# Layer 3's affinities in a pair of neighbouring PSUM banks, with one mask add over both, and new turns

## The chip, the cores and the metric

The kernel runs on the 8 cores of one Trainium2 chip. Each core takes 8 of the 64 samples and runs the same program on its own data, and no core talks to another. The metric is the device time of the slowest core in microseconds (us).

## What is computed

A chain of four layers over x of 64 samples x 64 rows x 256 columns, all in float32. The first selects columns (a score per column, a threshold at the median key, a mask that scales what is kept). The second and third are attention layers with layer norms that are scaled and shifted per sample. The last, layer 3, is a graph attention over the first 20 rows of each sample, in two directions d, each with 16 heads of width 16. It is the one that the edited code lines belong to:

```python
kv = self_feat[:, :ng]
qh = (self_feat @ Wq.T + bq).reshape(B, N, H, dh)
kh = (kv @ Wk.T + bk).reshape(B, ng, H, dh)
aff = jnp.einsum('bnhd,bmhd->bnhm', qh, kh) * (1.0 / np.sqrt(dh))
mask = cond_adj[:, :, None, :] > 0
aff = jnp.where(mask, aff, NEG) + label_bias[:, :, None, :]
w = jax.nn.softmax(aff, axis=-1)
out_t = jnp.einsum('bnhm,bmf->bnhf', w, kv)
out = jnp.einsum('bnhf,hgf->bnhg', out_t, Wout) + bout.reshape(H, F // H)
...
output = output + _gat_attention(self_feat, cond, vb, Wq[d], bq[d], Wk[d], bk[d], Wout[d], bout[d])
...
return exp_v + relu(output)
```

## The kernel before

A core's 512 rows are cut into two groups of four samples, group 0 and group 1, of two tiles of 128 rows each. Every engine has one queue. Its code is written as generators ("streams"): one for each group, a few for shared work (the selection of columns, rows made from the condition, clears, the adjacency mask), and each `yield` ends a step. A string per engine, `ORDER`, says from which stream the next step comes: "0" and "1" are the groups, "p" and "q" the selection, "a" the side work, "i" the clears, "j" the adjacency. So the order of the rows in a queue is written out by hand, and only waits on semaphores move them in time.

Each group has four PSUM banks, A to D, allocated as two pairs of neighbours, (A, B) and (C, D). In layer 3 the key projection (line 814) writes bank B, and VectorE spreads the keys from there into block form (`kbd3`, line 1179). Per unit u (tile t = u // 2, direction d = u % 2) TensorE writes the affinities of the even heads' rows into B and of the others into D (`affinities`, lines 842 to 848). VectorE adds the mask `tmask`, one instruction for each bank (line 1212), takes the maximum (line 1216); POOL adds the negated maximum (line 375), ScalarE takes the exponent (line 526), TensorE turns the tile in bank A (`turn3`, line 858), ScalarE copies it out (line 529), TensorE weighs the values (`weigh3`, line 872) into bank C, and VectorE divides (`divide`, lines 1188 and 1191). The values (`values`, line 829) are made in C too and moved out by ScalarE (line 519). TensorE's affinities of unit u + 1 wait until unit u's masked sums are written (`l3_z`).

In layer 1, VectorE spreads the keys into blocks (line 1052, two rows per step, two steps per group) and then takes maxima (line 1061) and differences (line 1066) for four units per group. Between them it has the adjacency stream: line 989 multiplies the int32 adjacency by a row of weights (`adjw`), and line 992 counts. ScalarE clears two large tiles per layer, `vbd` and `vbd3` (line 405), into which POOL then writes slots (lines 300 and 306). POOL adds the output bias to the residual (`x1b`, line 329), makes the summed row `bout` (line 311) and the product `outb_row` (line 314), and later `h1b`, the sum of the first residual and a row from `sample_rows` (line 334), once per tile and group. VectorE's line 1084 uses the same residual and another row of `sample_rows`. That tensor comes back by DMA from `kept`, to which SyncE writes `side_rows` when ScalarE's line 413 is done.

Of the kernel before, what the change touches and what calls it, by code (L numbers as in the profile page):

```python
# [10 lines left out]
H, D = 16, 16  # L11
KC = C // P
# [32 lines left out]
    "act": "ippa0i1a0i0a10101001101a01a0a010a1110i1000100101001101001a100010010101110111010111",  # L45
    "pool": "i00i1ia1a010ai001110001001i0110101010010110a011a11",
    "pe": "pqppqqappqqpqpqa0a01000a111100a010101101001001a101a101011000010100a0010111010010100100010011010011a1111000a10111110110a11",
    "dve": "ppqppqqpqpqa0a0101a10j0a00011011101001011011ja0011000101j1001000100000101010110111100j110101010a11100001111110011",
# [40 lines left out]
def build(nc, a, out):  # L89
    ctx = ExitStack()  # L90
    with ctx:
# [294 lines left out]
        def _(act):  # L386
# [39 lines left out]
            def group(g):  # L426
# [90 lines left out]
                for h in range(HQ):  # L517
                    at = slice(KEY * h, KEY * h + NG)
                    i = act.activation(vbd3[g][at, :, :, :, h, 0:D].rearrange("p b d q e -> p (b d) q e"),  # L519
                                       C_[at].rearrange("p (x q e) -> p x q e", q=HQ, e=D), ACT.Copy)  # L520
# [13 lines left out]
        def _(pe):  # L534
# [132 lines left out]
            def group(g):  # L667
# [145 lines left out]
                for d in range(2):  # L813
                    i = project_t(B_[:, d * KC * GB * NG:(d + 1) * KC * GB * NG], f"L3k{d}", lambda k: sft_b[:, k, :, 0:NG], GB * NG)
# [6 lines left out]
                def values():  # L821
                    o = WEIGHTS.index("L3o0")
                    for b in range(GB):
                        for d in range(2):
                            for k in range(KC):
                                for h in range(HQ):
                                    heads = w[:, o + d, k, :].rearrange("p (q h e) -> p q h e", h=HQ, e=D)[:, :, h, :]
                                    at = (b * 2 + d) * HQ * D
                                    i = pe.matmul(C_[KEY * h:KEY * h + NG, at:at + HQ * D], sft_b[:, k, b, 0:NG], heads,  # L829
# [3 lines left out]
                def affinities(u):  # L833
# [6 lines left out]
                    for c in range(KC):  # L840
                        for b in range(2):
                            for r, bk_ in enumerate((B_, D_)):
# [18 lines left out]
                def weigh3(u):  # L861
# [6 lines left out]
                    for j in range(4):  # L868
                        q = (j % 2) * 2 + j // 2
                        for b in range(2):  # L870
                            at = q * HQ * (D + 1)
                            i = pe.matmul(C_[64 * b:64 * b + 64, at:at + HQ * (D + 1)], p3t[g][:, u % 2, j, 64 * b:64 * b + 64],  # L872
# [20 lines left out]
        def _(dve):  # L893
# [134 lines left out]
            def group(g):  # L1028
# [145 lines left out]
                for d in range(2):  # L1174
                    if d == 1:
                        yield
                    for k in range(KC):
                        at = (d * KC + k) * GB * NG
                        i = dve.scalar_tensor_tensor(kbd3[g][:, d, k].rearrange("p h b j -> p h (b j)"), bc(B_[:, at:at + GB * NG], 1, HR),
# [4 lines left out]
                def divide(u):  # L1184
                    t, d = u // 2, u % 2
                    dve.wait_ge(s["l3_av", g], u + 1)
                    o = C_[:, 0:H * (D + 1)].rearrange("p (h d) -> p h d", h=H)
# [12 lines left out]
                for u in range(4):  # L1200
# [9 lines left out]
                    for r, bk_ in enumerate((B_, D_)):  # L1210
                        at = d * KC * HR * NG
                        i = dve.tensor_tensor(zz[:, r, :, 0:NG], bk_[:, at:at + KC * HR * NG].rearrange("p (h j) -> p h j", j=NG),  # L1212
                                              bc(tmask[:, d, tile0 + t, :], 1, KC * HR), ALU.add)
                    i.then_inc(s["l3_z", g], 1)
# [74 lines left out]
```

## Time and profile before

| what | value |
|---|---|
| median of the timed runs | 142.02 us (2 runs, 141.84 and 142.19) |
| profiled execution, its own time | 137.68 us |
| its span, slowest core (core 7) | 135.9 us |
| spans of the other cores | 133.5 to 134.3 us |
| busy: TensorE, weight load, VectorE | 110.1 us (81%), 86.3 us (64%), 101.3 us (75%) |
| busy: ScalarE, POOL | 58.9 us (43%), 45.7 us (34%) |
| chain that ended last | TensorE 44%, DMA 16%, issue 14%, VectorE 12%, ScalarE 7%, POOL 4% |

The span runs from the first to the last instruction of a core; the profiled execution's own time has 1.8 us more around it. PE is TensorE, DVE VectorE, ACT ScalarE, SP SyncE. A row's bracket says how long the engine had been idle ahead of it and what ended the wait. Instructions of one kind that follow one another are merged into one row with their count. The trace is that of core 7 unless another is named.

### The profile page before, as it was taken

Reading aid. Unit: us, or ns where it says so; the run is one execution under the profiler, and the core shown is the slowest. Engines: PE = TensorE matmul, PEld = TensorE weight load, DVE = VectorE, ACT = ScalarE, POOL = GpSimd, SP = SyncE. Lnnn points to the kernel's source line nnn. Section 1 sums busy time; section 2 is a strip of 40 time slices with the busy share of each in tenths; the row PEclk is TensorE's granted clock in tenths of the full one; section 3 lists DMA queues with packets and bytes.
Section 4 is the critical chain, followed back from the end, with each engine's and each line's share of the span. In section 5 each row is a group of like instructions: output and inputs, shape, how many; then the busy total and the mean of one; then the engine's idle time right before and its main releaser. Section 6 shows DMA issues by size and latency. Waiting matters only on the chain.

```text
span 135.9 us, 3196 instructions; the slowest of 8 cores (133.5 to 135.9 us)
## 1 busy us (share of the span) xinstructions
PE 110.1 (81%) x1268; PEld 86.3 (64%) x1268; DVE 101.3 (75%) x253; ACT 58.9 (43%) x118; POOL 45.7 (34%) x62
## 2 busy tenths in 40 slices
PE   0579995999999999625999777999997899877740
PEld 0578673577876787403787546868886698766520
DVE  0129899989989998868987769887977327568863
ACT  3920002449275894801124508131477434583430
POOL 6000006790000002534448823495015552227230
PEclk9999965589999999996589999999999999999996
DMA  2999999995289300000000000000000000001011
GB/s 76 210 302 282 308 286 259 218 405 236 24 175 211 72 0 2 5 0 0 0 0 0 0 2 0 7 0 0 0 5 0 5 0 0 5 5 39 7 53 62
DMA packets 4879, 11.08 MB, mean 82 GB/s; under 512 B 504, under 2 KB 3448, under 8 KB 4480
## 3 DMA queue, kind: packets, MB, share of 16 engines
q1 hardware_dynamic: 4304, 10.50, 28.4%
q10 hardware_dynamic: 560, 0.38, 1.4%
q8 instruction: 10, 0.16, 0.5%
q14 instruction: 5, 0.04, 0.1%
HBM read 10.33 MB, written 0.55 MB: 80 GB/s over the span
## 4 chain that ended last, share of the span: by engine, by line
PE 44%; DMA 16%; issue 14%; DVE 12%; ACT 7%; POOL 4%; SPq 0%; ACTq 0%; POOLq 0%; DVEq 0%
PE bank L541 15%; DMA sample_rows<-kept 7%; DMA x<-in_x 5%; PE bank L549 4%; DMA kept<-side_rows 4%; PE bank L556 3%; PE bank L829 3%; PE bank L608 3%; PE bank L577 3%; ACT vbd L519 2%; POOL rstd L321 2%; PE bank L845 2%; PE bank L569 2%; POOL x L334 2%; PE bank L872 1%
## 5 line engine op out<-in xcount | busy, mean ns | idle before, releaser
L541 PE MATMUL bank<-ht,w 128*128 128x256 f32 x48 | 14.8, 467 | 1.0 <-ACT ht L467 0.9
L321 POOL TENSOR_TENSOR rstd<-mv,neg_half 128x2 f32<-128x2 f32 x8 | 5.8, 731 | 26.3 <-DVE mv L1010 22.5
L541 PEld LDWEIGHTS bank<-ht,w 128*128 128x128 f32 x48 | 10.7, 235 | 4.5 <-ACT ht L467 1.5
L375 POOL TENSOR_TENSOR z<-z,max 128x320 f32<-128x320 f32 x8 | 5.8, 726 | 17.6 <-DVE max L1216 17.4
L334 POOL TENSOR_TENSOR x<-h,sample_rows 128x256 f32<-128x256 f32 x4 | 2.9, 726 | 25.6 <-DVE h L1077 25.6
L541 PE MATMUL bank<-orow,w 128*128 128x80 f32 (+1 forms) x64 | 11.1, 329 | 0.0
L541 PEld LDWEIGHTS bank<-orow,w 128*128 128x128 f32 x64 | 9.4, 191 | 0.8 <-ACT orow L504 0.2
L577 PE MATMUL bank<-ident,z 128*128 128x128 f32 x24 | 4.7, 321 | 6.1 <-DVE z L1016 6.1
L556 PE MATMUL bank<-w,ht 128*128 128x256 f32 x32 | 8.4, 417 | 0.0
L598 PE MATMUL bank<-small,x 128*128 128x2 f32 x16 | 3.7, 351 | 5.9 <-DMA x<-in_x 5.9
L577 PEld LDWEIGHTS bank<-ident,z 128*128 128x128 f32 x24 | 3.1, 157 | 7.7 <-DVE z L1016 7.1
L556 PEld LDWEIGHTS bank<-w,ht 128*128 128x128 f32 x32 | 6.7, 215 | 1.3 <-issue 0.2
L598 PEld LDWEIGHTS bank<-small,x 128*128 128x128 f32 x16 | 3.6, 327 | 5.9 <-DMA small<-in_small 4.7
L872 PE MATMUL bank<-vbd,probt 128*64 128x68 f32 x128 | 5.3, 228 | 1.6 <-ACT probt L529 1.6
L512 ACT ACTIVATE prob<-bank,q0b 128x256 f32<-128x256 f32 x8 | 3.3, 468 | 7.0 <-PE bank L541 7.0
L858 PE MATMUL bank<-ident,z 128*128 128x128 f32 x32 | 5.0, 285 | 1.7 <-ACT z L526 1.5
L405 ACT ACTIVATE vbd<-neg_half 128x1088 f32<-128x1088 f32 (+1 forms) x4 | 6.3, 1564 | 0.0
L529 ACT ACTIVATE probt<-bank 128x512 f32<-128x512 f32 x8 | 4.7, 597 | 3.6 <-PE bank L858 3.6
L1016 DVE TENSOR_SCALAR z<-x,mv,rstd 128x256 f32<-128x256 f32 x12 | 4.4, 409 | 2.4 <-POOL rstd L321 2.4
L1212 DVE TENSOR_TENSOR z<-bank,tmask 128x160 f32<-128x160 f32 x16 | 4.4, 317 | 2.3 <-PE bank L845 2.3
L872 PEld LDWEIGHTS bank<-vbd,probt 128*64 128x64 f32 x128 | 4.3, 136 | 2.8 <-ACT probt L529 2.3
L519 ACT ACTIVATE vbd<-bank 20x512 f32<-20x512 f32 x8 | 4.8, 606 | 2.4 <-PE bank L829 2.3
(168 smaller groups left out, 287.7 us busy)
## 6 DMA issues: line engine op xcount, KB each, us to landing
w<-in_w SPq DMA_DIRECT2D x2, 1024.0 KB, 14.9
w<-in_w SPq DMA_DIRECT2D x1, 1792.0 KB, 26.2
sample_rows<-kept SPq DMA_DIRECT2D x2, 768.0 KB, 8.6
rowvec<-in_rowvec SPq DMA_DIRECT2D x1, 902.0 KB, 13.1
adj<-in_adj SPq DMA_DIRECT2D x1, 880.0 KB, 22.9
first_w<-in_first_w SPq DMA_DIRECT2D x1, 768.0 KB, 16.0
first_w<-in_first_w SPq DMA_DIRECT2D x1, 512.0 KB, 7.3
cond_row<-in_cond SPq DMA_DIRECT2D x2, 256.0 KB, 19.1
```

Source lines behind the costliest of these rows:

```text
L321: pool.tensor_tensor(rstd[g][:], mv[g][:, :, 1], neg_half[:], ALU.pow).then_inc(s[name + "_rs", g], 1)
L334: pool.tensor_tensor(h1b[g][:, t], h1[g][:, t], bias1_row[:, TG * g + t], ALU.add).then_inc(s[f"l1_hb{t}", g], 1)
L375: pool.tensor_tensor(zz, zz, bc(max3[g][:, u % 2, :], 2, NG), ALU.add).then_inc(s["l3_sub", g], 1)
L405: act.activation(whole, neg_half[:, 0:1].to_broadcast([P, 2176 if tile is vbd3 else 1088]), ACT.Copy, scale=0.0).then_inc(s[cleared, g], 1)
L519: i = act.activation(vbd3[g][at, :, :, :, h, 0:D].rearrange("p b d q e -> p (b d) q e"), C_[at].rearrange("p (x q e) -> p x q e", q=HQ, e= ...
L541: i = pe.matmul(dst[:, mh * n:(mh + 1) * n], W(name, k, mh * P, mh * P + P), rhs(k), start=(k == 0), stop=(k == KC - 1))
L549: i = pe.matmul(dst[:, 0:C], src[:, k, t * P:(t + 1) * P], W(name, k), start=(k == 0), stop=(k == KC - 1))
L556: i = pe.matmul(dst[:, t * C:(t + 1) * C], src[:, k, t * P:(t + 1) * P], W(name, k), start=(k == 0), stop=(k == KC - 1))
L577: i = pe.transpose(dst[:, i_ * P:(i_ + 1) * P], src[:, i_, j * P:(j + 1) * P], ident[:])
L598: i = pe.matmul(B_[:, at:at + 2], x[g][:, t, k * P:(k + 1) * P], mean_of, start=True, stop=True)
L858: i = pe.transpose(A_[:, j * P:(j + 1) * P], zz[:, j * P:(j + 1) * P], ident[:])
L872: i = pe.matmul(C_[64 * b:64 * b + 64, at:at + HQ * (D + 1)], p3t[g][:, u % 2, j, 64 * b:64 * b + 64], vbd3[g][:, 2 * t + b, d, q].rearran ...
```

## The change

In layer 3 the affinities go to banks C and D, which are neighbours, and the key projection goes to C with them. Values and outputs go to B. The mask add is then one instruction over both banks of the pair, 128 x 2 x 8 x 20, with the mask repeated over both. `both` is the pair (C, D), a name that layer 2 already uses. The four strings of `ORDER` are new.

```diff
-    "pool": "i00i1ia1a010ai001110001001i0110101010010110a011a11",
+    "pool": "i00ii1i1aa100i0a0111000100a101a1010101010011001111",
...
             for h in range(HQ):
                 at = slice(KEY * h, KEY * h + NG)
                 i = act.activation(vbd3[g][at, :, :, :, h, 0:D].rearrange("p b d q e -> p (b d) q e"),
-                                   C_[at].rearrange("p (x q e) -> p x q e", q=HQ, e=D), ACT.Copy)
+                                   B_[at].rearrange("p (x q e) -> p x q e", q=HQ, e=D), ACT.Copy)
...
-                    i = project_t(B_[:, d * KC * GB * NG:(d + 1) * KC * GB * NG], f"L3k{d}", lambda k: sft_b[:, k, :, 0:NG], GB * NG)
+                    i = project_t(C_[:, d * KC * GB * NG:(d + 1) * KC * GB * NG], f"L3k{d}", lambda k: sft_b[:, k, :, 0:NG], GB * NG)
...
-                                    i = pe.matmul(C_[KEY * h:KEY * h + NG, at:at + HQ * D], sft_b[:, k, b, 0:NG], heads,
+                                    i = pe.matmul(B_[KEY * h:KEY * h + NG, at:at + HQ * D], sft_b[:, k, b, 0:NG], heads,
...
-                            for r, bk_ in enumerate((B_, D_)):
+                            for r, bk_ in enumerate((C_, D_)):
...
-                            i = pe.matmul(C_[64 * b:64 * b + 64, at:at + HQ * (D + 1)], p3t[g][:, u % 2, j, 64 * b:64 * b + 64],
+                            i = pe.matmul(B_[64 * b:64 * b + 64, at:at + HQ * (D + 1)], p3t[g][:, u % 2, j, 64 * b:64 * b + 64],
...
-                        i = dve.scalar_tensor_tensor(kbd3[g][:, d, k].rearrange("p h b j -> p h (b j)"), bc(B_[:, at:at + GB * NG], 1, HR),
+                        i = dve.scalar_tensor_tensor(kbd3[g][:, d, k].rearrange("p h b j -> p h (b j)"), bc(C_[:, at:at + GB * NG], 1, HR),
...
-                    o = C_[:, 0:H * (D + 1)].rearrange("p (h d) -> p h d", h=H)
+                    o = B_[:, 0:H * (D + 1)].rearrange("p (h d) -> p h d", h=H)
...
-                    for r, bk_ in enumerate((B_, D_)):
-                        at = d * KC * HR * NG
-                        i = dve.tensor_tensor(zz[:, r, :, 0:NG], bk_[:, at:at + KC * HR * NG].rearrange("p (h j) -> p h j", j=NG),
-                                              bc(tmask[:, d, tile0 + t, :], 1, KC * HR), ALU.add)
-                    i.then_inc(s["l3_z", g], 1)
+                    affinity = both[:, :, d * KC * HR * NG:(d + 1) * KC * HR * NG].rearrange("p r (h j) -> p r h j", j=NG)
+                    mask = bc(bc(tmask[:, d, tile0 + t, :], 1, KC * HR), 1, 2)
+                    dve.tensor_tensor(zz[:, :, :, 0:NG], affinity, mask, ALU.add).then_inc(s["l3_z", g], 1)
```

The strings move steps on every engine. In ScalarE's queue the two clears of `vbd3` (line 405) come directly behind group 1's `ht` (line 422), and the first query copy (line 435) behind them. In TensorE's queue group 1's key and query projections of layer 1 come before group 0's values, and in layer 2 group 1's transposes (line 577) before group 0's values. At three places the order of rows reads as follows; `bank00` is the pair (A, B) of group 0, `bank01` its pair (C, D), `bank10` and `bank11` are those of group 1.

VectorE, layer 1, from the block form of the keys (`kbd0` of group 0, `kbd1` of group 1) to the first maxima (`nmax10`, group 0), before:

```order
L1052 SCALAR_TENSOR_TENSOR kbd0<-bank01,small 128x4x128 x2
L989 TENSOR_TENSOR adjw<-adj,rowvec 128x1760
L1052 SCALAR_TENSOR_TENSOR kbd0<-bank01,small 128x4x128 x2
L970 TENSOR_SCALAR bv1<-small 128x2
L971 TENSOR_SCALAR q0b<-small 128x2
L972 TENSOR_SCALAR q0b<-small 128x2
L1061 TENSOR_REDUCE nmax10<-bank00 128x8
L1066 TENSOR_TENSOR prob0<-bank00,nmax10 128x512
L1061 TENSOR_REDUCE nmax10<-bank00 128x8
L1052 SCALAR_TENSOR_TENSOR kbd1<-bank11,small 128x4x128 x4
L1066 TENSOR_TENSOR prob0<-bank00,nmax10 128x512
```

The same stretch of VectorE's queue in the changed kernel:

```order
L1052 SCALAR_TENSOR_TENSOR kbd0<-bank01,small 128x4x128 x4
L1052 SCALAR_TENSOR_TENSOR kbd1<-bank11,small 128x4x128 x2
L989 TENSOR_TENSOR adjw<-adj,rowvec 128x1760
L1052 SCALAR_TENSOR_TENSOR kbd1<-bank11,small 128x4x128 x2
L1061 TENSOR_REDUCE nmax10<-bank00 128x8
L970 TENSOR_SCALAR bv1<-small 128x2
L971 TENSOR_SCALAR q0b<-small 128x2
L972 TENSOR_SCALAR q0b<-small 128x2
L1066 TENSOR_TENSOR prob0<-bank00,nmax10 128x512
L1061 TENSOR_REDUCE nmax10<-bank00 128x8
L1066 TENSOR_TENSOR prob0<-bank00,nmax10 128x512
```

All four key steps now come ahead of the first maximum, and `adjw` stands behind three of them.

POOL, from the reciprocal root of group 1's first norm (`rstd1`) to `h1b` of the first tiles (`x0` and `x1` are `h1b` of groups 0 and 1, `vbd1` and `vbd30` the slots of `vbd` and `vbd3`), difference:

```order
 L321 TENSOR_TENSOR rstd1<-mv1,neg_half 128x2
-L300 TENSOR_SCALAR vbd1<-small 128x64
+L306 COPY vbd30<-small 128x128
+L329 TENSOR_TENSOR x1b1<-x11,rowvec 128x512
 L311 TENSOR_TENSOR bout<-rowvec 128x256
-L329 TENSOR_TENSOR x1b1<-x11,rowvec 128x512
 L314 TENSOR_TENSOR outb_row<-cond_row,rowvec 128x1024
-L334 TENSOR_TENSOR x0<-h10,sample_rows 128x256
 L334 TENSOR_TENSOR x1<-h11,sample_rows 128x256
-L334 TENSOR_TENSOR x0<-h10,sample_rows 128x256
-L306 COPY vbd30<-small 128x128
+L334 TENSOR_TENSOR x0<-h10,sample_rows 128x256 x2
```

The copy into `vbd30`, which waits for ScalarE's first clear of `vbd3`, now stands ahead of `x1b1`, `bout` and `outb_row`; and group 1's `h1b` of the first tile stands ahead of group 0's.

VectorE, layer 3, group 1's last unit and the divides behind it (`z31`, `max31`, `rec31` are group 1's, `rec30` and `att10` group 0's), before:

```order
L1212 TENSOR_TENSOR z31<-bank10,tmask 128x8x20
L1212 TENSOR_TENSOR z31<-bank11,tmask 128x8x20
L1216 TENSOR_REDUCE max31<-z31 128x16
L1188 RECIPROCAL rec31<-bank11 128x16
L1191 TENSOR_TENSOR z1<-bank11,rec31 128x256
L1188 RECIPROCAL rec30<-bank01 128x16
L1191 TENSOR_TENSOR att10<-bank01,rec30 128x256
```

And in the changed kernel:

```order
L1212 TENSOR_TENSOR z31<-bank11,tmask 128x16x20
L1214 TENSOR_REDUCE max31<-z31 128x16
L1188 RECIPROCAL rec30<-bank00 128x16
L1191 TENSOR_TENSOR att10<-bank00,rec30 128x256
L1188 RECIPROCAL rec31<-bank10 128x16
L1191 TENSOR_TENSOR z1<-bank10,rec31 128x256
```

Two adds have become one over the pair, and the divide of group 0's last unit comes ahead of group 1's.

## Rows read from the trace of the kernel before

**Rows 1.** page, 40 slices of 3.4 us, in tenths: VectorE busy, clock granted

```profile
DVE  0129899989989998868987769887977327568863
...
PEclk9999965589999999996589999999999999999996
```

**Rows 2.** timeline 28 to 41 us: start, duration, engine, line, operation, [idle before]

```profile
29.00 1.29 ACT L422 ACTIVATE ht<-bank,side_t 128x64 f32<-128x64 f32 x4 [3.63 <-PE bank L577]
29.95 1.40 DVE L1052 SCALAR_TENSOR_TENSOR kbd<-bank,small 128x512 f32<-128x512 f32 x2
...
30.56 1.97 PE L686 MATMUL bank<-w,ht 128*64 128x128 f32 x32
...
31.41 1.99 DVE L989 TENSOR_TENSOR adjw<-adj,rowvec 128x1760 f32<-128x1760 int32 x1
31.45 2.02 ACT L405 ACTIVATE vbd<-neg_half 128x2176 f32<-128x2176 f32 x1
...
33.84 3.72 PE L541 MATMUL bank<-ht,w 128*128 128x256 f32 x16
...
37.50 1.97 PE L686 MATMUL bank<-w,ht 128*64 128x128 f32 x32
...
40.55 0.69 DVE L1061 TENSOR_REDUCE nmax<-bank 128x8 f32<-128x512 f32 x1 [0.47 <-PE bank L701]
```

**Rows 3.** timeline 18 to 31 us: VectorE's rows of two SBUF operands, and GpSimd

```profile
18.24 0.41 DVE L958 TENSOR_TENSOR side_rows<-kbd,side_rows 32x256 f32<-32x256 f32 x1
...
25.87 0.73 POOL L311 TENSOR_TENSOR bout<-rowvec 128x256 f32<-128x256 f32 x1
25.91 1.23 DVE L957 SCALAR_TENSOR_TENSOR side_rows<-orow,side 32x512 f32<-32x512 f32 x1
26.55 1.71 POOL L329 TENSOR_TENSOR x1b<-x,rowvec 128x512 f32<-128x512 f32 x1
27.17 1.37 DVE L958 TENSOR_TENSOR side_rows<-orow,side_rows 32x256 f32<-32x256 f32 x1
...
28.23 2.53 POOL L314 TENSOR_TENSOR outb_row<-cond_row,rowvec 128x1024 f32<-128x1024 f32 x1
```

**Rows 4.** timeline 53 to 58 us: end of the first layer, VectorE and GpSimd

```profile
53.74 0.42 DVE L1077 TENSOR_TENSOR h<-bank,x1b 128x256 f32<-128x256 f32 x1
...
54.24 0.73 POOL L334 TENSOR_TENSOR x<-h,sample_rows 128x256 f32<-128x256 f32 x1 [1.82 <-DVE h L1077]
...
55.07 0.48 DVE L1084 SCALAR_TENSOR_TENSOR z<-h,mv,sample_rows 128x256 f32<-128x256 f32 x1
...
56.10 0.41 DVE L1077 TENSOR_TENSOR h<-bank,x1b 128x256 f32<-128x256 f32 x1
...
57.26 0.41 POOL L306 COPY vbd<-small 128x128 f32<-128x128 f32 x1
```

**Rows 5.** VectorE by line and shape: count, busy us, mean ns, idle before

```profile
L1212 DVE TENSOR_TENSOR z<-bank,tmask 128x160 f32<-128x160 f32 x16 | 4.4, 317 | 2.3 <-PE bank L845 2.3
...
L1131 DVE TENSOR_TENSOR kbd<-bank,kbd 128x512 f32<-128x512 f32 x4 | 2.6, 673 | 0.1
...
L1137 DVE TENSOR_TENSOR x<-bank,qrec 128x256 f32<-128x256 f32 x4 | 1.7, 418 | 0.2 <-PE bank L787 0.2
```

**Rows 6.** timeline of the tail, 124 to 128 us

```profile
124.81 0.51 PE L845 MATMUL bank<-kbd,prob 64*64 64x80 f32 x16 [0.82 <-DVE z L1212]
...
127.54 0.55 DVE L1212 TENSOR_TENSOR z<-bank,tmask 128x160 f32<-128x160 f32 x2
```

**Rows 7.** timeline, group 1's key projection of layer 2

```profile
72.75 1.99 PE L541 MATMUL bank<-ht,w 128*128 128x256 f32 x8 [0.22 <-ACT ht L467]
```

**Rows 8.** timeline of core 1, the same stretch as rows 2

```profile
30.75 1.99 DVE L989 TENSOR_TENSOR adjw<-adj,rowvec 128x1760 f32<-128x1760 int32 x1 [0.96 <-DMA adj<-in_adj]
```

**Rows 9.** chain that ended last, in order of time: start, duration, what

```profile
36.47 10.15 DMA sample_rows<-kept
...
51.69 0.73 POOL x L334
```

More of the change, by code:

```diff
@@ L44 @@
 ORDER = {
-    "act": "ippa0i1a0i0a10101001101a01a0a010a1110i1000100101001101001a100010010101110111010111",
-    "pool": "i00i1ia1a010ai001110001001i0110101010010110a011a11",
-    "pe": "pqppqqappqqpqpqa0a01000a111100a010101101001001a101a101011000010100a0010111010010100100010011010011a1111000a10111110110a11",
-    "dve": "ppqppqqpqpqa0a0101a10j0a00011011101001011011ja0011000101j1001000100000101010110111100j110101010a11100001111110011",
+    "act": "piipa01iai0a010100101a01001101a1011010010001a0100110a1001100010011a001110110101111",
+    "pool": "i00ii1i1aa100i0a0111000100a101a1010101010011001111",
+    "pe": "pqppqqappqqpqpaq0a010110a01100a0a01100110a10aa1001101a101011000100100001011101001010010001a001101001111110001011111010111",
+    "dve": "ppqppqqpqpaq0a0101a1001j10a00011101001011011j001100010a1j10010001000001010101101111001j10101011011000011111010a11",
 }
```

## The prediction, made before the changed kernel ran

> **What bounds the kernel now.** I read the page's slices first, then the timeline of each stretch, then the chain of waits for the tail. VectorE is busy for eight or nine tenths of every slice from the fourth to the seventeenth (10 to 58 us), and TensorE's granted clock goes to its lower level, 1.2 of 2.4 GHz, in the sixth to ninth slice and again in the nineteenth to twenty-first [rows 1]. So there are three stretches with different limits. Up to about 58 us (set-up and layer 1) VectorE's queue sets the pace: of the rows between 30 and 41 us only one VectorE row shows a wait, 0.47 us at 40.55 for the energies [rows 2]. From about 62 to 121 us the two groups alternate on TensorE, and VectorE waits as often as it works. From 122 us the tail is one chain: group 1's add, affinities, divide, add, maximum, POOL, ScalarE, TensorE, ScalarE, TensorE, VectorE.
>
> **The combined add.** Sixteen adds of 128x160 go (mean 317 ns) and eight of 128x320 come. A pair took 0.55 us [rows 5, 6], since the second starts before the first has ended. The new shape does not occur from PSUM in a plain add. Nearest rows: 128x256 from one bank 418 ns and 128x512 over both banks of a pair 673 ns [rows 5]. The second also shows that a read over two banks is nothing special. On the line between them 320 columns cost 418 + 64 x (673 - 418)/256 = 482 ns. Each pair therefore saves 0.55 - 0.48 = 0.07 us; bounds 0 (if it costs what the pair did) and 0.13 (if it costs no more than the 256-column row). Eight times 0.07 is 0.56 us of VectorE time, but only three are on the path. Before 122 us the adds of group 0 wait for, or run beside, TensorE. In the tail group 1's last affinities start 0.82 us late because of the add [rows 6], so two adds ahead of them and the last one at 127.54 shorten it: 3 x 0.07 = **-0.2** (0 to -0.56 if every one counted).
> By the Trainium skill (VectorE: DVE Perf Modes, section on the TRN2 errata) an fp32 two-tensor add takes (N + 151)/0.96 ns, so 324 for 160 columns and 491 for 320; two back to back would be 648, and a pair saved 0.16 us, the tail -0.5 instead of -0.2. The trace bears out the single duration and not the doubling.
>
> **The banks that swap.** The key projection, the values, the affinities and the outputs do the same instructions on the same waits; each still writes a bank whose last reader it waited for before. Zero, hidden by nothing because nothing is added.
>
> **The new turns, first layer.** The multiplication adjw (two SBUF operands, 1.99 us) moves behind three of the four key-block steps instead of one; ScalarE's two clears of 2.02 us move ahead of its query copies; POOL's x1b of group 1, bout and outb_row wait for the first clear. The work that VectorE and TensorE have to do before group 1's values (37.50) is the same set in another order: TensorE's first energies now end at about 37.6, where group 1's value projection began [rows 2]. VectorE: key blocks from 29.95 at 0.66 to 0.70 us each (two took 1.40), six of them to 33.9 to 34.15 (group 1's projection keys are there by about 30.6 + 3.72/2 = 32.5, just in time for the fifth), adjw to about 36, two blocks to 37.35, so VectorE waits about 0.3 us for the first energies and then has four rows less than 0.7 us each and a small one up to the maximum at 40.55, which still waits for the same TensorE row. On this count the stretch ends where it did: 0, and I add **+0.1** (0 to +0.15) because group 0's first softmax steps now come 3 us later and ScalarE and TensorE catch up with less room.
>
> **POOL against VectorE.** The rows show that these two exclude each other. Line 958 took 0.41 us with POOL idle and 1.37 us when POOL's x1b add was in progress, ending 0.28 us after POOL's row ended (26.55 + 1.71 = 28.26); line 957 had run in front of that row, and POOL's row took 1.71 instead of half of 2.53 [rows 3]. Rows of VectorE that read PSUM beside one SBUF tile show none of it: 1.40 us at 29.95 under POOL's outb_row [rows 2, 3]. The Trainium skill (SBUF — State Buffer, Who interferes with whom) states the same as an exclusive lock between a VectorE instruction with two SBUF inputs and a GpSimd one that reads SBUF, where the later one blocks fully; the trace agrees (1.37 against 0.41 us). In this kernel's new order that happens at two places.
> First, hb0: POOL now serves group 1's add (line 334) before group 0's. Group 0's input has long been there, so the second add starts at once behind the first: about 54.95 to 55.67. VectorE's line 1084 (h1 and sample_rows, two SBUF tiles) is due at 55.07 [rows 4] and would end at 55.67 + 0.28 = 55.95 instead of 55.55. Behind it in the queue are group 1's divide and group 0's second residual, which started at 56.10 with no wait; that feeds the layer-norm chain which restarts TensorE. **+0.4**; bounds 0 (if POOL comes later than VectorE) and +0.45.
> Second, adjw: ScalarE's h of group 1 ends at 30.29, the clear at 32.3, POOL's slot copy (0.41, [rows 4]) at about 32.85, x1b at 34.05, bout (0.73) at 34.7, outb_row (2.53) at 37.25. VectorE reaches adjw at 33.9 to 34.15. Ahead of bout it loses nothing; behind bout 0.65 us, of which the 0.3 us wait for the energies absorbs half. **+0.15** (0 to +0.35); behind outb_row is a rival.
>
> **Layer 2.** Group 1's transposes go ahead of group 0's values, so its key projection no longer waits 0.22 us for ScalarE [rows 7]; group 0's exponent is later by about as much. **-0.1** (0 to -0.22). The other moves (POOL's sfb before add0, the last two divides and weighings) lie beside TensorE's work of 109 to 118 us or behind the chain's own 3 us from the last maximum to the last divide: 0. If that cover were gone the exchanged divide would cost its 0.7 us.
>
> **Sum.** -0.2 + 0 + 0.1 + 0.4 + 0.15 - 0.1 = +0.35 us on 137.68, the time of the profiled execution (span 135.9 and 1.8 around it). The two other runs have a median of 142.02, 4.34 us more than that; I carry this over as it is and predict 142.02 + 0.35 = **142.4 us**, no measurable change. What changes by less than 2% (2.8 us) a measurement of this kernel can hardly tell from none.
>
> **Rivals.**
> The new turns hide a load: core 1's adjw waited 0.96 us for the adjacency transfer before it could start at 30.75 [rows 8]; core 7, the slowest, did not wait. If in the timed runs a core with a late transfer is the slowest, adjw's later place hides all of it, and with the eight adds in full: 142.02 - 0.96 - 0.56 + 0.4 = 141.0. For it: the timed runs are longer, which could be slower loading. Against: the profile's slowest core shows none.
> adjw falls behind outb_row (the other side): if the fifth key block is late by 0.7 us or more, for instance because group 1's projection (due 0.1 us before it is needed) slips, POOL owns the port until 37.25, and adjw ends at 39.1 instead of 36: 3.1 less the 0.3 us of slack is 2.8, with the rest of the sum (+0.2) 142.02 + 3.0 = 145.0. For it: the margin is small. Against: VectorE arrives before bout in my count.
> The combined add gains nothing and the locks don't occur: 142.0 (-0.1 to +0.1); then the change does nothing that shows.
> sample_rows come late: side_rows are copied out 2.4 us later (behind one clear). The transfer landed at 46.6 and its first reader ran at 51.69 [rows 9], 5.0 us of cover; if only that shrank to below zero it would be slower. With 2.6 us left I give it 0.03; 1 us short would give 143.4.
> The clock: another pattern of idle TensorE could lengthen one of the half-rate stretches [rows 1]; eight matmuls that take 1.89 us at full clock would take nearly twice that, about +1.5 us, 143.9, or as much less.
>
> **How the numbers follow.** Forecast 0.48 (its own range 141.7 to 143.1), adjacency load hidden 0.2 (141.0), nothing shows 0.15 (142.0), behind outb_row 0.09 (145.0), clock 0.05, late rows 0.03. To leave two in ten out I cut the far half of the first rival and the second rival: 141.0 to 144.0. Faster by over 2% (below 139.2) 0.02, slower by over 2% (above 144.9) 0.06, else 0.92.
>
> **What would show it.** Line 1084's second row at 0.8 to 0.9 us beside a POOL row that starts before it; adjw between 2.0 and 2.7 us (over 4 us: the rival); line 1212 at 0.48 us x8; group 1's last affinities no more than 0.7 us late. Wrong if line 1084 keeps 0.48 us with POOL's row beside it, or if adjw's start moves past 34.7.

## The result, and the profile after

The changed kernel takes 136.58 us (median of 35 runs), the kernel before, run beside it, 137.84 us (34 runs). In some executions TensorE's granted clock stayed at 0.81 on some cores from about 32 us on; the medians count these slow executions, while the ratios, the mean spans and the cores named below leave them out. The ratio is 0.9943, 95% interval 0.9917 to 0.9969: a little faster, by 0.57% or 0.8 us, less than the 2% that a verdict of faster needs. The profiled execution of the changed kernel took 137.05 us; its slowest core is core 0, with a span of 135.3 us (core 7, 135.9 us, before). The forecast of 142.4 us stands on two runs of before that were high (141.84 and 142.19).

One core of one execution shows little of this, so I cut the timelines of all eight cores at the same VectorE rows and took the mean of each stretch:

| stretch, mean of eight cores, us | before | changed | difference | forecast |
|---|---|---|---|---|
| first residual (line 1035) to first h1 row (line 1084) | 33.53 | 32.88 | -0.65 | +0.25 |
| first to fourth h1 row | 10.85 | 11.35 | +0.50 | +0.4 |
| to group 1's key maximum (line 1104) | 12.05 | 11.46 | -0.58 | -0.1 |
| to the first divide of layer 3 (line 1191) | 34.16 | 34.16 | 0.00 | 0 |
| first to second divide | 10.82 | 10.74 | -0.08 | 0 |
| second to last divide | 11.64 | 11.67 | +0.03 | -0.2 |
| sum | 113.06 | 112.27 | -0.79 | +0.35 |

The cores differ in the sum by 0.7 (before) and 1.0 us (after, standard deviations), so the difference of the two means is good to about 0.5 us. One execution differs from another by as much: a kernel with the first layer's turns of before, the first experiment below, has 34.10 us in the first stretch, 0.56 more than before.

VectorE and the clock by slices on the page after, as in [rows 1]:

```profile
DVE  0219899859999998877989779886968337558783
...
PEclk9999955599999999996589999999999999999997
```

The first layer on core 0, timeline with [rows 2, 3] as its counterpart: the two rows of line 957 and 958 take 0.68 and 0.41 us now (1.23 and 1.37), since POOL's x1b comes at 32.05; adjw, behind three of the four key steps, stands beside bout and takes 2.44 us (1.99), and outb_row 4.12 (2.53).

```profile
24.51 3.48 PE L541 MATMUL bank<-ht,w 128*128 128x256 f32 x8 [0.17 <-issue]
25.54 0.68 DVE L957 SCALAR_TENSOR_TENSOR side_rows<-orow,side 32x512 f32<-32x512 f32 x1
26.25 0.41 DVE L958 TENSOR_TENSOR side_rows<-orow,side_rows 32x256 f32<-32x256 f32 x1
28.46 1.10 DVE L1024 TENSOR_SCALAR ht<-bank,side_t 128x64 f32<-128x64 f32 x4 [1.79 <-PE bank L577]
32.05 1.27 POOL L329 TENSOR_TENSOR x1b<-x,rowvec 128x512 f32<-128x512 f32 x1
33.28 0.74 POOL L311 TENSOR_TENSOR bout<-rowvec 128x256 f32<-128x256 f32 x1
33.42 2.44 DVE L989 TENSOR_TENSOR adjw<-adj,rowvec 128x1760 f32<-128x1760 int32 x1
33.98 4.12 POOL L314 TENSOR_TENSOR outb_row<-cond_row,rowvec 128x1024 f32<-128x1024 f32 x1
```

Core 4 of the same execution: group 0's key projection takes 1.97 us instead of 3.48, and VectorE waits 0.28 us for TensorE instead of 1.79.

```profile
22.98 1.97 PE L541 MATMUL bank<-ht,w 128*128 128x256 f32 x8 [0.16 <-issue]
25.43 1.10 DVE L1024 TENSOR_SCALAR ht<-bank,side_t 128x64 f32<-128x64 f32 x4 [0.28 <-PE bank L577]
```

The reason stands in the stretch 24 to 26 us of core 0 and of core 4 (busy time of PE, PEld, DVE, ACT, POOL, then the granted clock): the lower level, 1.2 GHz, on the one and the upper, 2.4, on the other.

```profile
24.00:26.00 2.00, 1.83 (x7) 1.25 (x5) 1.93 (x6) 0.00 (x0) 0.41 (x1) 0.50 1.14 225
```

```profile
24.00:26.00 2.00, 2.00 (x13) 1.77 (x12) 1.67 (x5) 0.52 (x2) 0.00 (x0) 1.00 1.10 230
```

The end of the first layer on core 0, as in [rows 4]: POOL's two adds are one row of 1.41 us, and VectorE's second row of line 1084 takes 0.86 us (0.48).

```profile
53.48 0.43 DVE L1077 TENSOR_TENSOR h<-bank,x1b 128x256 f32<-128x256 f32 x1 [0.25 <-PE bank L549]
53.99 1.41 POOL L334 TENSOR_TENSOR x<-h,sample_rows 128x256 f32<-128x256 f32 x2 [15.89 <-DVE h L1077]
54.81 0.86 DVE L1084 SCALAR_TENSOR_TENSOR z<-h,mv,sample_rows 128x256 f32<-128x256 f32 x1
56.22 0.41 DVE L1077 TENSOR_TENSOR h<-bank,x1b 128x256 f32<-128x256 f32 x1
```

Group 1's key projection of layer 2, which no longer waits for ScalarE [rows 7], the group of the combined adds [rows 5], and the add of the tail [rows 6]:

```profile
72.25 1.89 PE L541 MATMUL bank<-ht,w 128*128 128x256 f32 x8
```

```profile
L1212 DVE TENSOR_TENSOR z<-bank,tmask 128x320 f32<-128x320 f32 x8 | 3.9, 484 | 2.5 <-PE bank L845 2.5
```

```profile
124.27 0.51 PE L845 MATMUL bank<-kbd,prob 64*64 64x80 f32 x16 [0.69 <-DVE z L1212]
127.00 0.48 DVE L1212 TENSOR_TENSOR z<-bank,tmask 128x320 f32<-128x320 f32 x1
```

sample_rows, a rival of the forecast, is not late. In the chain of waits its transfer starts at 34.49 (36.47 before, on core 7 [rows 9]; the rival had it later) and lands at 45.36. That is 8.6 us ahead of POOL's row in the chain and 6.8 us ahead of its first reader, now VectorE's line 1084 at 52.12.

```profile
34.49 10.87 DMA sample_rows<-kept
45.35 0.02 issue
45.38 0.02 POOLq L333
45.39 8.56 issue
```

### The profile page after: what moved, and what is told of

Its sections match the earlier page's. It is cut to its first block, busy times and chain, and to the rows that moved or that the text cites. A ratio compares the mean times of both kernels' runs of the same rounds, so it can differ in the third digit from the quotient of the medians.

```text
span 135.3 us, 3187 instructions; the slowest of 8 cores (131.6 to 135.3 us)
## 1 busy us (share of the span) xinstructions
PE 109.9 (81%) x1268; PEld 86.6 (64%) x1268; DVE 100.5 (74%) x245; ACT 57.1 (42%) x117; POOL 46.7 (35%) x62
## 4 chain that ended last, share of the span: by engine, by line
PE 43%; issue 17%; DMA 14%; DVE 10%; ACT 8%; POOL 6%; SPq 0%; ACTq 0%; POOLq 0%; DVEq 0%
PE bank L541 15%; DMA sample_rows<-kept 8%; DMA x<-in_x 4%; PE bank L549 4%; PE bank L556 3%; PE bank L829 3%; PE bank L577 3%; PE bank L608 3%; POOL z L375 2%; ACT vbd L519 2%; POOL rstd L321 2%; PE bank L569 2%; PE bank L787 1%; PE bank L858 1%; ACT vbd L405 1%
## 5 line engine op out<-in xcount | busy, mean ns | idle before, releaser
L422 ACT ACTIVATE ht<-bank,side_t 128x64 f32<-128x64 f32 x8 | 2.6, 403 | 8.5 <-PE bank L577 8.5
```

## Experiments

Theory 1: the new turns carry the gain, in the first layer and in layer 2, and the two new lock places give part of it back. Theory 2: the combined add carries it. Behind most ratios stands the change of the mean span: the mean over all eight cores and the timed executions, less that of before on the same chip, with a standard error in brackets. It scatters less from one execution to the next than the slowest core does.

**The add alone.** All edits of the change but the four strings of `ORDER`, which stay as before; of the add:

```diff
-                    for r, bk_ in enumerate((B_, D_)):
...
+                    dve.tensor_tensor(zz[:, :, :, 0:NG], affinity, mask, ALU.add).then_inc(s["l3_z", g], 1)
```

> The swapped banks and the combined add, with the turns of the kernel before. Theory 1, the new turns carry the gain: the ratio to before lies between 0.998 and 1.000, line 1212 reads 0.48 us x8 (0.55 for a pair before), and of the eight cores' mean stage times only the tail moves, by -0.1 to -0.2 us (16.47 us before, from the fourth add of layer 3 to the last divide). Theory 2, the combined add carries it: the ratio is that of the whole change, 0.994, with the stretches from the first to the fourth add (15.55 us before) and the tail shorter by 0.07 us for each add on the path, 0.5 us or more together.

Ratio 1.000 (0.9945 to 1.0055), mean span -0.12 us (0.17). From the second to the last divide it is 11.44 us on all eight cores, where before seven of eight show 11.62 to 11.64; layer 2's start (12.04) is as before. The first layer, whose turns are those of before, has 34.10 us in this execution (33.53). Theory 2 falls: the add is worth 0.2 us, in the tail.

**The turns alone.** The four strings, with the code of before; for instance

```diff
-    "pool": "i00i1ia1a010ai001110001001i0110101010010110a011a11",
+    "pool": "i00ii1i1aa100i0a0111000100a101a1010101010011001111",
```

> The new turns alone, with the two separate adds and the banks of before. Theory 1 (turns): the ratio is 0.994 to 0.997; mean over the cores: first residual to first h1 32.9 us (33.5 before), h1 stage 11.35 (10.85 before), layer 2's start 11.5 (12.0 before). Theory 2 (add): no faster than before, 0.999 to 1.003, since what the turns give in the first layer the two adds' lock at h1 takes back.

Ratio 0.9986 (0.9943 to 1.0029), mean span -0.62 us (0.13). The stretches are those of the changed kernel (33.09, 11.35, 11.52), and the tail keeps 11.63 to 11.74 on the four cores without a low clock there. The ratio misses the expected 0.994 to 0.997 and alone decides nothing; span and stretches speak for theory 1.

On the other four cores the clock is at its lower level for 3.4 us between the second and the last divide, and that stretch takes 12.29 to 12.47 us. This low stretch seems to come with the new turns: the profiles of the changed kernel, of this run and of the four after it show it on 11 of 48 cores, which lose 0.7 to 1.0 us there; those of before, of the add alone and of the lock's run below, all with the old turns, show it on none of 24. Since the slowest core counts, it may be why the ratios here gain less than the mean spans; that was not tested.

**POOL's first adds in the old order.**

```diff
-L334 TENSOR_TENSOR x1<-h11,sample_rows 128x256
 L334 TENSOR_TENSOR x0<-h10,sample_rows 128x256
+L334 TENSOR_TENSOR x1<-h11,sample_rows 128x256
```

> The changed kernel with one exchange undone: POOL serves group 0's first add of line 334 before group 1's again. If the lock costs what the forecast said, line 1084's second row is back at 0.48 us (0.86 changed), the stretch from the first to the fourth h1 row goes from 11.35 to 10.85 us, and the kernel is 0.4 to 0.5 us faster than the changed one (ratio to before about 0.990 to 0.991). If the lock is absorbed later (for instance in layer 2, whose start waits for TensorE's clock), the stretch is shorter but the ratio stays at 0.994.

The stretch to the fourth h1 row falls from 11.35 to 10.97 us on every core: the lock costs 0.38 us there, and 0.12 over before (10.85) stay without it. The time doesn't show it: ratio 1.0001 (0.9955 to 1.0048), whose interval leaves out both expectations (0.990 to 0.991, and 0.994), mean span -0.68 us (0.12), which is what the add and the turns give together (-0.74). Whether it is absorbed or lost in the scatter this run can't say.

**Layer 2's move undone.** TensorE's transposes of group 1 behind group 0's values, ScalarE's copy of group 1 behind group 0's exponent.

```diff
-L577 MATMUL bank11<-ident,z1 128x128 x4
 L556 MATMUL bank01<-w,ht0 128x256 x8
+L577 MATMUL bank11<-ident,z1 128x128 x4
```

> The changed kernel with layer 2's move undone: TensorE has group 1's transposes behind group 0's values, ScalarE group 1's copy behind group 0's key exponent. If that move gave the 0.6 us by which the stretch from the fourth h1 row to group 1's key maximum is shorter (12.0 before, 11.5 after, mean of the cores), it is 12.0 again and the ratio 0.998 to 0.999. If the 0.6 us come from TensorE's clock (its low stretch lay elsewhere), the stretch changes by 0.1 to 0.2 us at cores whose low stretch lies alike, and the ratio stays within 0.002 of 0.994.

The stretch is 11.82 us (11.46), the mean span -0.37 us (0.11) against -0.74 for the add and the turns together: the first puts the move at 0.36 us, the second, good to 0.2, agrees; I had 0.1. The ratio is 0.9997 (0.9956 to 1.0039). Core 2 of both kernels, whose low stretches lie alike around this place, shows why. TensorE's rows in the changed kernel:

```profile
65.17 2.88 PE L556 MATMUL bank<-w,ht 128*128 128x256 f32 x8
67.89 0.60 PE L577 MATMUL bank<-ident,z 128*128 128x128 f32 x4
```

And with the move undone:

```profile
64.56 4.70 PE L556 MATMUL bank<-w,ht 128*128 128x256 f32 x16
69.09 0.60 PE L577 MATMUL bank<-ident,z 128*128 128x128 f32 x4
70.35 1.99 PE L541 MATMUL bank<-ht,w 128*128 128x256 f32 x8 [0.22 <-ACT ht L467]
```

The transposes wait for values that run at the lower clock for part of their time. On core 7, where the clock had risen before the values, the undone stretch is 11.34 us against 11.16 on the changed kernel's cores 3 to 5; on core 2 it is 12.53 against 11.95.

**x1b early again.** POOL's add ahead of the slot copy.

```diff
-L306 COPY vbd30<-small 128x128
 L329 TENSOR_TENSOR x1b1<-x11,rowvec 128x512
+L306 COPY vbd30<-small 128x128
```

> The changed kernel with POOL's x1b of group 1 (line 329) ahead of the slot copy again, so that it runs beside VectorE's lines 957 and 958 as before. Theory A, the first layer gained because that lock went: line 958 is back at about 1.37 us (0.41 changed) and line 957 near 1.23 (0.68); on cores whose group 0 key projection ran at the full clock (1.97 us, first residual to first h1 32.4 us) the stretch grows by 0.8 to 1.2 us, on the others (33.8 us, VectorE waits 1.8 us for TensorE there anyway) it stays. Theory B, it is TensorE's clock alone: the locks come back and the stretch stays at 32.4 on the one kind of core and 33.8 on the other.

Ratio 1.0013 (0.9974 to 1.0052), mean span +0.25 us (0.11): the gain is gone. No core is under 33.24 us in the first layer (32.4 at best changed). The rows of core 2:

```profile
25.52 1.26 POOL L329 TENSOR_TENSOR x1b<-x,rowvec 128x512 f32<-128x512 f32 x1 [0.92 <-DVE z L1016]
25.73 1.59 DVE L957 SCALAR_TENSOR_TENSOR side_rows<-orow,side 32x512 f32<-32x512 f32 x1
32.29 2.36 POOL L314 TENSOR_TENSOR outb_row<-cond_row,rowvec 128x1024 f32<-128x1024 f32 x1
32.98 3.52 DVE L989 TENSOR_TENSOR adjw<-adj,rowvec 128x1760 f32<-128x1760 int32 x1
```

The lock fell on line 957, not 958 as expected, and adjw came to stand behind outb_row: 2.86 to 3.52 us instead of 2.44. So this run undoes two things. The lock's share shows on cores 0 and 1, where TensorE's clock was back at its upper level 1.4 and 1.7 us after the first residual: 33.26 us, against 32.40 and 32.41 on the changed kernel's cores 2 and 6, where it was back after 1.8 and 1.9 us. Of these 0.86 us only 0.18 arise from adjw on.

**adjw early again.** Behind group 0's first key block.

```diff
 L1052 SCALAR_TENSOR_TENSOR kbd0<-bank01,small 128x4x128 x2
+L989 TENSOR_TENSOR adjw<-adj,rowvec 128x1760
 L1052 SCALAR_TENSOR_TENSOR kbd0<-bank01,small 128x4x128 x2
 L1052 SCALAR_TENSOR_TENSOR kbd1<-bank11,small 128x4x128 x2
-L989 TENSOR_TENSOR adjw<-adj,rowvec 128x1760
```

> The changed kernel with adjw back behind group 0's first key block. Theory A2, the later adjw hides the adjacency load: adjw shows waits for the load of 0.5 to 2.5 us on the cores where group 1's projections come early, the stretch from the first residual to the first h1 is 33.0 us or more on every core (32.4 at best changed), and the mean over the cores rises by 0.4 to 1.0 us. Theory B: adjw takes 1.99 us (2.44 changed, no POOL row beside it), no wait of the load shows that the later adjw would not have had elsewhere, and the mean stays at 32.9 or falls by up to 0.4 us.

Ratio 1.0043 (1.0007 to 1.008), mean span +0.19 us (0.11): the interval lies wholly above that of the changed kernel. The mean of the first layer rises to 33.35 us, as expected; that every core would show 33.0 or more was not so (32.55 on core 1, 32.53 on core 6). adjw waits for its load on seven cores, longest on 3 and 4, which take 34.10 and 34.25 us; core 4:

```profile
30.11 2.45 DVE L989 TENSOR_TENSOR adjw<-adj,rowvec 128x1760 f32<-128x1760 int32 x1 [1.85 <-DMA adj<-in_adj]
```

**The lock alone away, in the kernel before.** bout and x1b wait for line 958.

```diff
                 pool.wait_ge(s["ld_row"], 16)
+                pool.wait_ge(s["p_turned"], 2)
                 pool.tensor_tensor(bout[:], ROW("L3bout0"), ROW("L3bout1"), ALU.add).then_inc(s["p_bout"], 1)
```

> The kernel before with one wait added: POOL's bout (and so x1b of group 1 behind it) waits for VectorE's line 958, so that neither runs beside lines 957 and 958; nothing else is moved. Theory A1, the lock carries the first layer's gain alone: lines 957 and 958 take 0.68 and 0.41 us (1.23, 1.37), the mean stretch from the first residual to the first h1 row falls from 33.5 to 34.1 us to 32.9, ratio 0.995. Theory A2, lock and adjacency load hide each other, and only both moves together pay: adjw is reached earlier but waits for its load on most cores (up to 1.9 us; 0.5 to 1.0 on three cores before), the stretch falls by less than 0.4 us, ratio 0.997 to 1.000.

Lines 957 and 958 take 0.68 and 0.41 us, and the first layer stays at 33.54 (33.53): adjw is reached earlier and waits 0.41 to 2.56 us for its load on all eight cores. On the three that wait least it takes 2.27 to 2.72 us itself. Theory A2 holds by these rows; no ratio was measured. Core 0 (lines are one higher here):

```profile
29.95 1.99 DVE L990 TENSOR_TENSOR adjw<-adj,rowvec 128x1760 f32<-128x1760 int32 x1 [2.01 <-DMA adj<-in_adj]
```

**Both, in the kernel before.** The same wait, and VectorE's key blocks, adjw and first maximum in the changed order.

```diff
-L989 TENSOR_TENSOR adjw<-adj,rowvec 128x1760
 L1052 SCALAR_TENSOR_TENSOR kbd0<-bank01,small 128x4x128 x2
+L1052 SCALAR_TENSOR_TENSOR kbd1<-bank11,small 128x4x128 x2
+L989 TENSOR_TENSOR adjw<-adj,rowvec 128x1760
```

> The kernel before with two edits of the first layer: POOL's bout and x1b of group 1 wait for VectorE's line 958 (as tried alone), and VectorE takes the key blocks, adjw and the first maximum in the changed kernel's order. Theory A2 (lock and load hide each other): adjw hardly waits for its load, the mean from the first residual to the first h1 row falls from 33.5 to 34.1 us to 32.8 to 33.0, ratio 0.993 to 0.996. If the gain needs TensorE's and ScalarE's new turns as well (group 1's key projection comes behind group 0's energies in this one, so its key blocks are late), the stretch stays above 33.3 us and the ratio at 0.997 to 1.000.

Ratio 1.0308 (1.0198 to 1.0417), and 36.4 us in the first layer: far slower than either expectation. With TensorE's old turns group 1's key projection comes behind group 0's energies, and its key blocks are late by over 3 us. Core 5:

```profile
35.24 1.41 DVE L1053 SCALAR_TENSOR_TENSOR kbd<-bank,small 128x512 f32<-128x512 f32 x2 [3.20 <-PE bank L542]
36.57 1.98 DVE L990 TENSOR_TENSOR adjw<-adj,rowvec 128x1760 f32<-128x1760 int32 x1
```

So the first layer's gain needs moves on three engines together: adjw behind its load, POOL off VectorE's rows, and TensorE's early projections of group 1, without which VectorE's new order costs more than it gives. The projections alone were not undone in the changed kernel.

**The clock in the first layer.** Matmuls that nothing reads, in a bank that is free, where TensorE waits between 13 and 20 us.

```diff
+            def fill():
+                for n in range(13):
+                    yield
+                    pe.matmul(bank[0][BD][:, 0:P], ident[:], ident[:], start=True, stop=True)
```

> The changed kernel with 13 more TensorE matmuls of 128x128 (into a bank that is free then, never read) in the places between 13 and 20 us where TensorE waits. Theory B, the granted clock decides the first layer: if they keep it at its upper level, group 0's key projection takes 1.97 us on all cores (3.5 on those with a long low stretch), and the stretch to the first h1 row is 32.4 to 32.6 us on all (32.9 mean changed). If the clock falls nevertheless, the spread between cores stays, and the stretch is up to 0.5 us longer, by the matmuls that the chain waits for.

The clock stays at its upper level up to 54 us and later on all cores, and the first layer takes 32.39 to 32.42 us on all eight cores, where the changed kernel has 32.39 to 33.92. Its page:

```profile
PEclk9999999999999999955599999999999999999686
```

So the spread between cores there is the clock's. But from the second to the last divide it is 12.40 us on seven cores and 13.27 on one (11.4 changed), and the ratio is 1.0015 (0.998 to 1.005), mean span -0.05 us (0.10). The kernel before was not run with its clock held up.

**The clock in layer 2.** The same with 18 matmuls of 128x256 between 55 and 64 us.

```diff
+                    pe.matmul(bank[0][BB][:, 0:C], ident[:], w[:, 0, 0, :], start=True, stop=True)
```

> The changed kernel with 18 more TensorE matmuls of 128x256 (into a bank that is free then, never read) in TensorE's waits between 55 and 64 us, ahead of layer 2's projections. If they keep the clock at its upper level, group 0's key projection of layer 2 takes 1.97 us (3.78) and the stretch from the fourth h1 row to group 1's key maximum falls from 11.5 to 9.5 to 10.0 us on all cores: 1.5 to 2 us, ratio to before about 0.98. If the stretch stays at 11.2 or more, the clock was not what sets layer 2's start, or it falls in spite of them.

The low stretch at 57 to 68 us is gone on all cores, and the stretch is 11.43 to 11.45 us on each: no gain. The ratio is 1.0048 (1.0021 to 1.0076), as the stretches behind it grow: 34.44 to 34.98 us to the first divide (34.16), 12.40 or more from the second to the last. VectorE's queue seems to set the stretch at the upper clock: on core 3 it has no wait from 62.4 to 71.8 us, and the first maximum stands behind the mask's reduction of 1.94 us:

```profile
64.38 1.94 DVE L1005 TENSOR_REDUCE tmask<-adjw 128x160 f32<-128x1760 f32 x1
66.24 0.73 DVE L1026 TENSOR_SCALAR z<-x,mv,rstd 128x256 f32<-128x256 f32 x2
66.88 0.68 DVE L1114 TENSOR_REDUCE kmax<-q1t 128x8 f32<-128x512 f32 x1
```

**Both locks away.** bout and outb_row ahead of the slot copy, behind the wait for line 958, and POOL's first adds in the old order.

```diff
+L311 TENSOR_TENSOR bout<-rowvec 128x256
+L314 TENSOR_TENSOR outb_row<-cond_row,rowvec 128x1024
 L306 COPY vbd30<-small 128x128
 L329 TENSOR_TENSOR x1b1<-x11,rowvec 128x512
-L311 TENSOR_TENSOR bout<-rowvec 128x256
-L314 TENSOR_TENSOR outb_row<-cond_row,rowvec 128x1024
```

> The changed kernel without its two lock places (bout and outb_row ahead of the slot copy behind a wait for line 958, group 0's first add of line 334 ahead of group 1's), beside the changed kernel on the same chip. If both locks lie on the path: adjw to first h1 row 18.24 us (18.69), first to fourth h1 row 10.97 (11.35), 0.8 us less than the changed kernel and 1.5 less than before, ratio to before 0.988 to 0.990. If VectorE's later waits absorb adjw's part: 0.4 us less than the changed kernel, 0.991 to 0.992.

On cores 0 to 3 adjw to the first h1 row takes 18.49 to 18.50 us (18.69 changed), and the h1 rows 10.97 to 10.98 (11.35): adjw's lock is worth 0.19 us and line 1084's 0.37. The same cores of the changed kernel, run once more beside it, gave 18.68 to 18.70 and 11.35 to 11.36. No ratio was measured, here or in two further runs of this kind, one with POOL's wait in place of another.

**Without the locks, with the clock held up.** The same with five wide matmuls between 13 and 20 us.

```diff
+                for n in (128, 256, 512, 512, 512):
+                    yield
+                    pe.matmul(bank[0][BD][:, 0:n], ident[:], first_w[:, 0].rearrange("p k c -> p (k c)")[:, 0:n], start=True, stop=True)
```

> The kernel without the locks, with five wide matmuls (128 to 512 columns, never read) between 13 and 20 us. If they keep the clock up there, the spread of the first layer goes (32.0 to 32.4 us on every core, 0.5 us less on the mean), and with the end at 11.44 the ratio is 0.984 to 0.987. If the clock still falls on some cores, or the end is 12.3 us, it is no better than without them: 0.988 to 0.991.

The first layer takes 32.21 to 32.71 us, the h1 rows 10.97 and the sum 111.26, but from group 1's key maximum to the first divide it is 34.48 (34.16). The ratio, 1.0005 (0.9925 to 1.0086), decides nothing; the mean span is -0.66 us (0.33). A further run gave no ratio. Next the same with POOL's wait for line 958 in place of one that it needs no more:

```diff
-                pool.wait_ge(s["ld_row"], 16)
+                pool.wait_ge(s["p_turned"], 2)
```

> The same kernel as e16_all. On undisturbed executions: 32.2 us to the first h1 row on nearly every core, 10.97, 11.2 to 11.6 and 34.16 in the next three stretches, 11.44 or, on cores with a low stretch of the clock in the tail, 12.3 from the second divide to the last; ratio to before 0.982 to 0.988.

136.52 us against 137.42: ratio 0.9908 (0.9867 to 0.9949), mean span -1.36 us (0.15). Stretches 32.37, 10.98, 11.23 and 34.16 us; an earlier run of this kernel, without a ratio, has 32.22 us on cores 0, 1 and 5 and 33.55 on core 4 in the first, and 34.15 to 34.17 on all four in the last. It is 0.9% faster than before, less than the 1.2 to 1.8% expected; its interval overlaps that of the changed kernel, so that it beats that one too is likely and not shown. The sum of its stretches is 110.97 us, 2.1 less than before, of which the span shows 1.36. Its first residual came at 18.1 us (17.5 before), perhaps later for the five matmuls ahead of it; that wasn't tested.

## Why the prediction was wrong

The predicted time failed at two steps.

**The step "The two other runs have a median of 142.02, 4.34 us more than that; I carry this over as it is" failed.** The profiled execution's 137.68 us was the usual time (137.84 over 34 runs), and the two runs were the high ones. This alone is 4.2 us of the miss of 5.8. The sign of the sum is 1.1 (+0.35 forecast, -0.8 by the ratio), and the rest is that the two medians lie 1.26 us apart, 0.5 more than the ratio says.

**The step "The new turns, first layer ... On this count the stretch ends where it did: 0, and I add +0.1" failed.** Measured: -0.65 us in the mean, with adjw's lock in it (+0.19). The path was wrong: I counted VectorE's queue alone, and on core 7 alone, the slowest core of one execution. On that core TensorE made group 0's key projection at the lower clock, and VectorE waited for it even behind the lock on line 958:

```profile
25.00 3.46 PE L541 MATMUL bank<-ht,w 128*128 128x256 f32 x8 [0.17 <-issue]
28.94 1.10 DVE L1024 TENSOR_SCALAR ht<-bank,side_t 128x64 f32<-128x64 f32 x4 [0.39 <-PE bank L577]
```

There the lock cost nothing that showed, and the whole stretch did end where it had: the clock was back at its upper level 9.3 us after the first residual and the stretch took 33.84 us; cores 0 and 1 of the changed kernel, with 9.4 and 9.2 us, took 33.92 and 33.82, and VectorE waits 1.79 and 1.71 us for TensorE instead. Where the clock is back sooner, VectorE's queue does set the pace. Before, cores 2 and 5 had the lock alone and took 32.77 and 32.64 us, core 1 had the lock and 0.96 us of waiting for the load and took 33.81; the changed kernel's cores 2 to 6 took 32.40 to 32.53. Both rows were in my hands [rows 3, 8]; I used one for a loss elsewhere and the other for a rival.

How much of the -0.65 is the queues' order and how much the clock is open. Before, the clock was back only 9.0 to 9.3 us after the first residual on five cores (0, 3, 4, 6 and 7), in the changed kernel on two. Comparing cores with alike clocks I estimate 0.2 us for the order in this pair of executions. The other execution with the old first layer, that of the add alone, lost more: four of its cores waited 0.71 to 1.35 us for the load and took 33.58 to 34.18 us with the clock back within 7.0 us of the residual. What doesn't hang on one execution is the mean span, -0.62 us (0.13) for the turns alone, and that it was lost again when x1b or adjw went back.

The other terms, each by its step:

- **Combined add, -0.2.** 484 ns against 482 worked out; 11.64 to 11.44 us from the second to the last divide. Right. It is hidden by the cores whose clock falls in the tail (12.3 us on two of eight), which is why the mean shows +0.03. By the add formula of the Trainium skill (VectorE: DVE Perf Modes, The TRN2 errata) 320 columns come to 491 ns, an estimate, and the trace agrees (484). The pair had taken 0.55 us, so the tail gained 0.2, not the 0.5 that doubling the formula's 324 ns for 160 columns gives.
- **Banks that swap, 0.** In the run that had them with the old turns the stretch to the first divide stayed at 34.16 us. Right.
- **hb0, +0.4.** Line 1084's second row 0.86 us beside POOL, 0.38 us on that stretch. Right. The Trainium skill (SBUF — State Buffer, Who interferes with whom) has the later of the two engines block fully. The trace agrees here (0.86 against 0.48 us) and at adjw (2.44 against 1.99).
- **adjw behind bout, +0.15.** The row grew by 0.45 us and the path by 0.19. Right; that VectorE's next wait absorbs the rest was the forecast's reason and was not looked at further.
- **Layer 2, -0.1.** The right mechanism, its size off: 0.36 us by the run without it, since the values that the transposes waited behind run partly at the lower clock. The stretch fell by 0.58; the remaining 0.2 us is within what the clock's place makes of it (11.2 to 12.0 us on the changed kernel's cores) and wasn't settled. The forecast had nothing for the tail's low clock.

Of the rivals, the hidden load had the mechanism of the gain (its 0.96 us for core 1 was of the right order). adjw behind outb_row occurred only with x1b early. sample_rows were not late. The clock, at 0.05, was weighed as a disturbance; it decides up to 1.5 us of the changed kernel's first layer on a core, and it hid the gain on core 7, from which I forecast.

## What to carry to other kernels

Count a reordered stage on every core of the profile, not on the slowest, and note for each where its low clock lies: a wait for a load or a lock that the slowest core hides behind slow matmuls may be what another core waits for. Take away one of two waits that hide each other and nothing is gained; here moves on three engines had to come together. And two timed runs that lie 3% from the profiled execution are no base to add a difference of 0.3% to.

## What the runs showed of the hardware

In the profiled execution of the changed kernel TensorE's granted clock falls on all cores between 15 and 18 us, in the set-up, around matmuls of 1 and 8 columns (14.2 to 16.3 us on core 0). It comes back at different times: it was low for 10.2 to 10.3 us on cores 0, 1 and 7, for 6.8 us on cores 3 to 5 and for 3.4 us on cores 2 and 6. Where it was back within 6.6 us of the first residual the first layer took 32.40 to 32.53 us; 7.5 us (core 7) went with 33.01, and 9.2 to 9.4 with 33.82 to 33.92, 1.5 us more.

TensorE stops once near the end for 0.6 to 1.4 us with no releaser, at the same place of its program on all cores of before and of the changed kernel, with 1092 matmul records ahead of it. Core 5 of the changed kernel:

```profile
116.41 0.37 PE L845 MATMUL bank<-kbd,prob 64*64 64x80 f32 x8 [1.08 <-issue]
```

With thirteen more matmuls (26 records) the stop, 0.4 to 0.75 us, had 1093 records ahead of it on all cores and so came earlier in the program, ahead of the last of the values:

```profile
116.29 0.23 PE L829 MATMUL bank<-w,orow 128*20 128x64 f32 x1 [0.75 <-issue]
```

There the tail took 12.4 us on seven cores. With five wide ones (10 records) 1092 records were ahead of it, and the tail kept 11.4 to 11.7 us on nearly all cores. So in these runs the stop stands behind the same count of records, whatever comes next. What it is, and whether it is what made the tail longer, no run shows.

One more wait in POOL's program cost 0.33 us far behind it: from group 1's key maximum to the first divide 34.50 to 34.52 us on all cores of the kernel before with the wait, 34.15 to 34.17 without. POOL's line 355 starts 0.49 us behind the end of the row that releases it instead of 0.15, on core 0 of the kernel before and of the one with the wait:

```profile
83.89 1.05 POOL L355 TENSOR_TENSOR kbd<-mask_bd,krec 128x512 f32<-128x512 f32 x1 [2.14 <-DVE krec L1120]
```

```profile
84.83 1.05 POOL L356 TENSOR_TENSOR kbd<-mask_bd,krec 128x512 f32<-128x512 f32 x1 [2.48 <-DVE krec L1121]
```

With that wait in place of another it was 34.16 again. Why is open.
